# Transposing attention probabilities as two half tiles into two banks, in stages 0 and 1 of a decoder on one core

**Profile.** How to read it: one execution, slowest core, us unless ns; L and a number is a source line. 1 busy time by engine, 2 the same in 40 slices (tenths; PEclk the granted TensorE clock), 3 DMA queues, 4 the chain that set the end, 5 groups by cost and what they waited for, 6 DMA issues and landing times. The chain is left out here.

```text
span 4637.3 us, 73215 instructions
## 1 busy us (share of the span) xinstructions
PE 4078.8 (88%) x20812; PEld 2584.7 (56%) x20812; DVE 2407.1 (52%) x6402; ACT 1780.5 (38%) x4369; POOL 1229.8 (27%) x2211
## 2 busy tenths in 40 slices
PE   7999999989988878788778999996899999699998
PEld 5666666655554546566564555543333333577877
DVE  4445454455546556555544665653566764434343
ACT  4444444444434431111104666663355555211111
POOL 2222222233324324233224655553000000000000
PEclk9999999989999989889887998987799999899999
DMA  1000000011001010000001101101544441000000
GB/s 63 14 14 14 14 14 7 9 35 44 24 17 34 17 41 1 27 14 14 27 13 36 34 25 28 33 24 43 171 101 120 103 119 43 21 27 14 26 15 14
DMA packets 132764, 168.69 MB, mean 36 GB/s; under 512 B 20852, under 2 KB 95348, under 8 KB 131700
## 3 DMA queue, kind: packets, MB, share of 16 engines
q1 hardware_dynamic: 132600, 166.92, 12.6%
HBM read 114.91 MB, written 51.38 MB: 36 GB/s over the span
## 5 line engine op out<-in xcount | busy, mean ns | idle before, releaser
L344 POOL TENSOR_SCALAR arena<-arena 128x512 f32<-128x512 f32 (+3 forms) x800 | 464.6, 583 | 1192.2 <-DVE arena L457 1125.8
L436 ACT ACTIVATE arena<-bank,arena 128x512 f32<-128x512 f32 (+3 forms) x768 | 439.9, 578 | 298.0 <-DVE arena L453 293.8
L453 DVE TENSOR_REDUCE arena<-bank 128x1 f32<-128x512 f32 (+3 forms) x768 | 415.9, 547 | 214.4 <-PE bank L379 133.2
L1397 DVE TENSOR_REDUCE arena<-bank 128x1 f32<-128x512 f32 x512 | 339.7, 688 | 205.5 <-PE bank L1170 200.2
L389 PE MATMUL bank<-consts,arena 128*128 128x128 f32 x2304 | 367.8, 287 | 77.4 <-POOL arena L344 72.7
L227 POOL TENSOR_TENSOR small<-small,consts 128x4 f32<-128x4 f32 x48 | 48.8, 1016 | 1453.8 <-DVE small L207 1440.9
L1324 ACT ACTIVATE arena<-bank 128x512 f32<-128x512 f32 x512 | 295.8, 597 | 286.2 <-PE bank L1181 272.3
L375 PE MATMUL bank<-arena 64*128 64x512 f32 (+3 forms) x1536 | 393.2, 536 | 9.5 <-ACT arena L436 7.6
L389 PEld LDWEIGHTS bank<-consts,arena 128*128 128x128 f32 x2304 | 247.0, 142 | 225.1 <-issue 120.2
L1587 PE MATMUL bank<-experts_parts 128*128 128x512 f32 x1440 | 352.5, 395 | 15.2 <-DVE experts_parts L1709 14.4
L156 ACT ACTIVATE arena<-bank 128x512 f32<-128x512 f32 (+1 forms) x152 | 90.8, 597 | 645.3 <-PE bank L1850 250.8
(11 more groups left out here) (259 smaller groups left out, 7174.7 us busy)
## 6 DMA issues: line engine op xcount, KB each, us to landing
tokens_after<-result SPq DMA_DIRECT2D x40, 512.0 KB, 3.2
tokens<-tokens_after SPq DMA_DIRECT2D x40, 512.0 KB, 4.1
residual<-tokens_after SPq DMA_DIRECT2D x40, 512.0 KB, 3.9
l1x_q_rows<-arena_parts SPq DMA_DIRECT2D x24, 512.0 KB, 3.8
l1x_k_rows<-arena_parts SPq DMA_DIRECT2D x24, 512.0 KB, 3.8
arena_parts<-l1x_q_rows SPq DMA_DIRECT2D x64, 192.0 KB, 4.6
arena_parts<-l1x_k_rows SPq DMA_DIRECT2D x64, 192.0 KB, 5.0
weights_more<-l1a_inverse_rows SPq DMA_DIRECT2D x128, 64.0 KB, 2.0
```

The costliest lines, as they stand in the source:

```text
L344: nc.gpsimd.tensor_scalar(pr, pr, A.rinv[:, u:u + 1], 1.0, ALU.mult, ALU.mult).then_inc(A.probs_ready, 1)
L436: nc.scalar.activation(A.probs[:, u % P_SLOTS, 0:nk], A.S[u % PAIR_BANKS][:, 0:nk], ACT.Exp, bias=A.negmax[:, u:u + 1], accum_out=A.sums[: ...
L453: nc.vector.tensor_reduce(A.negmax[:, u:u + 1], A.S[u % PAIR_BANKS][:, 0:nk], AX, ALU.max, negate=True).then_inc(A.negmax_ready, 1)
L1397: nc.vector.tensor_reduce(negmax[g % 2][:, qt, column:column + 1], S[turn_of(n)], AX, ALU.max, negate=True).then_inc(max_done, 1)
```

**Timings so far.**

| what | value |
|---|---|
| time, median of 3 runs | 4651.63 us (4645.71 to 4666.01) |
| the profiled execution's own time, and its span | 4639.09 us, 4637.3 us |
| mean granted TensorE clock, as a share of full speed | 0.929 |
| busy share of the span: PE, PEld, DVE, ACT, POOL | 88%, 56%, 52%, 38%, 27% |
| busy in the first 880 us (stage 0): PE, DVE, ACT, POOL | 787.73, 443.23, 382.73, 259.54 us |
| granted clock in the first 880 us | 0.98 |
| one transposing matmul (L389), 128x128, median | 273 ns, 2304 of them, from 51.1 to 1692.4 us |

**Reference program.**

```python
def _L0_attn_ref(resid, W_Q, W_K, W_V, W_out, b_out):      # stage 0: 16 heads of 64, causal
    q = jnp.einsum('bsd,dhe->bshe', resid, W_Q).reshape(batch, seq, 8, 2, 64)
    k = jnp.einsum('bsd,dge->bsge', resid, W_K)
    v = jnp.einsum('bsd,dge->bsge', resid, W_V)
    scores = jnp.einsum('bqgre,bkge->bgrqk', q, k) / jnp.sqrt(jnp.float32(64))
    probs = jax.nn.softmax(jnp.where(causal_mask, jnp.float32(-1000000.0), scores), axis=-1)
    z = jnp.einsum('bgrqk,bkge->bqgre', probs, v).reshape(batch, seq, 16, 64)
    return jnp.einsum('bshe,ehd->bsd', z, W_out) + b_out

def _L0_xattn_ref(x, context, Wq, Wk, Wv, Wout, bout):     # stage 1: 8 heads of 64, all 512 keys
    sim = jnp.einsum('bihd,bjhd->bhij', q, k) * 64 ** (-0.5)
    attn = jax.nn.softmax(sim, axis=-1)
    out = jnp.einsum('bhij,bjhd->bihd', attn, v).reshape(b, n, 512)
    return out @ Wout + bout
...
x = _layernorm(x + _L0_attn_ref(x, ...), axis=-1)
x = _layernorm(x + _L0_xattn_ref(x, ctx_768, ...), axis=-1)
...
```

**Change tried.** In the attentions of stages 0 and 1, each 128x128 transpose is made as two: one reads the upper 64 queries (partitions 0 to 63), one the lower 64, each with a 64x64 corner of the identity as the moving operand. All upper halves of a pair of units go to one bank, side by side, and all lower halves to another. A semaphore for each half replaces the one of the unit. ScalarE copies the upper halves of both units, VectorE the lower ones, each once both units are transposed; the number of copies and their elements stay as they were. The three banks still rotate: TensorE waits for both copies that free a pair's banks ahead of the pair's first transpose. In the causal mask, the second of the two mask products writes 64 columns instead of 128.

```diff
--- before.py
+++ after.py
@@ -376,18 +376,27 @@
         if A.causal:
             rows = slice(64 * j, 64 * j + 64)
             for r in range(2):
-                last = nc.tensor.matmul(S[:, nk - P:nk], A.ident_halves[rows, r, :], A.future_halves[rows, r, :], start=False, stop=(r == 1))
+                last = nc.tensor.matmul(S[:, nk - P + 64 * r:nk], A.ident_halves[rows, r, :], A.future_halves[rows, r, 64 * r:], start=False, stop=(r == 1))
         last.then_inc(A.scores_ready, 1)
 
     def transposes(u):
+
         pe.wait_ge(A.probs_ready, at(b, U, u + 1))
         if u < 2:
             pe.wait_ge(A.y_added, at(b, QT, 0))
-        if u >= 3:
-            pe.wait_ge(A.probsT_copied[(u - 3) % 2], at(b, U // 2, (u - 3) // 2 + 1))
-        for k in range(pair_keys(A, u)):
-            last = nc.tensor.transpose(A.TB[u % 3][:, k * P:(k + 1) * P], A.probs[:, u % P_SLOTS, k * P:(k + 1) * P], A.ident)
-        last.then_inc(A.probsT_ready, 1)
+        if u % 2 == 0:
+            for c in (u - 3, u - 2):
+                if c >= 0:
+                    pe.wait_ge(A.probsT_copied[c % 2], at(b, U // 2, c // 2 + 1))
+        apart(pe, A.passed["pe"])
+        n = pair_keys(A, u)
+        for k in range(n):
+            for half in range(2):
+                rows = slice(64 * half, 64 * half + 64)
+                c0 = 64 * (n * (u % 2) + k)
+                last = nc.tensor.transpose(A.TB[(u - u % 2 + half) % 3][:, c0:c0 + 64], A.probs[rows, u % P_SLOTS, k * P:(k + 1) * P], A.ident[rows, rows])
+                if k == n - 1:
+                    last.then_inc(A.probsT_ready[half], 1)
 
     def values(pair):
         for e in range(2):
@@ -414,13 +423,15 @@
 def pair_copy(nc, eng, A, b, u):
 
     U = QT * A.heads
-    pair, qt, j = pair_unit(u)
+    pair, qt, _ = pair_unit(u)
     n = pair_keys(A, u)
-    eng.wait_ge(A.probsT_ready, at(b, U, u + 1))
+    half = 0 if eng is nc.scalar else 1
+    eng.wait_ge(A.probsT_ready[half], at(b, U, u + 2))
     eng.wait_ge(A.values_done, at(b, A.heads // 2, pair - 1))
-    out = A.probsT[:, pair % 2, j, 0:n, qt * P:(qt + 1) * P]
-    in_ = A.TB[u % 3][:, 0:n * P].rearrange("p (k q) -> p k q", k=n)
-    if j == 0:
+    q0 = qt * P + 64 * half
+    out = A.probsT[:, pair % 2, :, 0:n, q0:q0 + 64]
+    in_ = A.TB[(u + half) % 3][:, 0:2 * n * 64].rearrange("p (j k q) -> p j k q", j=2, k=n)
+    if half == 0:
         nc.scalar.activation(out, in_, ACT.Copy).then_inc(A.probsT_copied[0], 1)
     else:
         nc.vector.tensor_copy(out, in_).then_inc(A.probsT_copied[1], 1)
@@ -432,14 +443,15 @@
     def exps(u):
         nk = pair_keys(A, u) * P
         act.wait_ge(A.negmax_ready, at(b, U, u + 1))
-        act.wait_ge(A.probsT_ready, at(b, U, u - P_SLOTS + 1))
+        for half in range(2):
+            act.wait_ge(A.probsT_ready[half], at(b, U, u - P_SLOTS + 1))
         nc.scalar.activation(A.probs[:, u % P_SLOTS, 0:nk], A.S[u % PAIR_BANKS][:, 0:nk], ACT.Exp,
                              bias=A.negmax[:, u:u + 1], accum_out=A.sums[:, u:u + 1]).then_inc(A.exp_done, 1)
 
     for i in range(U + PAIR_LAG):
         v = i - PAIR_LAG
         if v >= 0 and v % 2 == 0:
-            pair_copy(nc, act, A, b, v)
+            pair_copy(nc, nc.scalar, A, b, v)
         if i < U:
             exps(i)
 
@@ -471,7 +483,7 @@
             rinv(i - 1)
         v = i - PAIR_LAG
         if 0 <= v < U and v % 2 == 1:
-            pair_copy(nc, dve, A, b, v)
+            pair_copy(nc, nc.vector, A, b, v - 1)
         v = i - PAIR_VALUES_LAG - 2
         if v >= 0 and v % (2 * QT) == 0:
             copy_z(v // (2 * QT))
@@ -661,8 +673,8 @@
                 L.heads, L.causal = heads, causal
                 L.scores_ready, L.negmax_ready, L.exp_done, L.rinv_ready = (
                     L.sem(s) for s in ("scores_ready", "negmax_ready", "exp_done", "rinv_ready"))
-                L.probs_ready, L.probsT_ready, L.values_done, L.z_copied = (
-                    L.sem(s) for s in ("probs_ready", "probsT_ready", "values_done", "z_copied"))
+                L.probs_ready, L.values_done, L.z_copied = (L.sem(s) for s in ("probs_ready", "values_done", "z_copied"))
+                L.probsT_ready = [L.sem("upper_probsT_ready"), L.sem("lower_probsT_ready")]
                 L.probsT_copied = [L.sem("probsT_copied_act"), L.sem("probsT_copied_dve")]
                 L.S, L.TB, L.Z = [banks[i][:] for i in range(PAIR_BANKS)], [banks[i][:] for i in range(4, 7)], banks[7][:]
                 L.J = L.TB[0:2]
```

**Forecast.** TensorE was taken to bound where the change acts: of 94 us at most (52 in stage 0, 42 in stage 1), 40 us were counted, all from stage 0, giving 4612 us, between 4555 and 4680 us.

**Outcome.** Run time went up by 1.1%.

The changed kernel takes 4711.64 us (median of 14 runs) where the kernel before takes 4653.43 us (14 runs): a ratio of 1.0112, 95% interval 1.0085 to 1.0139, so it is slower, by 1.1%. The profiled execution has a span of 4708.8 us, 71.5 us above that of before. The mean granted clock of TensorE fell from 0.929 to 0.906 of full speed. In what follows a stage ends with the last result of its layer norm (L215), and a batch row runs from the end of the last product with the values of one row to that of the next. Lines have moved: the transposes are L397 (L389 before), the values L408 (L399), ScalarE's copy L435 (L424), VectorE's copy L437 (L426).

What follows compares the result with a forecast made beforehand.

Steps and rivals of the forecast that it cites:

- the waits for whole pairs: Stages 0 and 1: ScalarE's copy waits for both units of a pair, starting some 0.1 to 0.3 us later; not priced separately.
- The cost of a tile: Transposes of stages 0 and 1: 117 ns falls to about 76 ns, saving 94 us at most over 2304 tiles.
- TensorE bounds: Stages 0 and 1: TensorE, busy about nine tenths of stage 0, sets the pace; 40 us net gain counted.
- longer waits for GpSimd's probabilities: Stages 0 and 1: a faster TensorE waits longer than its 72.7 us for GpSimd's probabilities; nothing net for stage 1.
- 40 of the 52 us of stage 0: Stage 0: most of the 52 us saved in transposes reaches the end, as shorter units leave ScalarE more room.
- ScalarE's pair: Stage 1: ScalarE needs 2.36 us for a pair, more than TensorE's step of 2.08 us, so nothing net there.
- The rival of the forecast: Halves run serially, saving nothing; later copies cost 0.15 us in each of 384 pairs, 58 us; about 4710 us; slower: 0.2.

**Why the prediction was wrong.**

The forecast was 4612 us, faster by 0.9%; measured was 4711.64 us, slower by 1.1% (1.0085 to 1.0139). In short: the work that the half tiles took from TensorE was not what set the pace; it became idle time, the idle TensorE was granted its lower clock for 240 us of stages 0 and 1 instead of 69 (about 44 us of time, an estimate), and the waits for whole pairs cost another 23 us.

- **The cost of a tile was right, and even better.** The forecast took 76 ns for a tile in two halves instead of 117 ns. Measured is 58 ns: 16 halves of a pair take 0.66 us where eight tiles took 1.09. That is 136 us of TensorE's work saved over the 2304 tiles, not 94. The two halves do overlap: one follows the other every 29 ns, while one alone takes 223 ns.
- **"TensorE bounds" was the step that failed.** A busy share of nine tenths was read as a bound. With nothing changed but every second transpose left out (94 us of TensorE's work less), the kernel before became no faster but slower, 1.0054 (1.0025 to 1.0084), and TensorE's wait for GpSimd's probabilities rose from 72.7 to 117.5 us. What the runs point to instead is a loop through all engines (scores, maximum, exponential, reciprocal, scaling, transpose, copy, values), in which each has gaps: in stage 1 the time from one wait of TensorE for the last probabilities of a group of four pairs to the next was 8.07 and 13.65 us before, 8.14 and 13.59 us after, and with GpSimd's scaling taken out of the changed kernel, stages 0 and 1 ended 38 us earlier at the same amount of lower clock. TensorE is a link of this loop: 12 more transposes put ahead of that wait in every group made a row of stage 0 10 us longer (136.6 us against 126.6, both with 6.8 us at the lower clock), nearly the whole of their 8 x 1.4 us. But less work in all tiles did not make the loop faster. The forecast did expect longer waits for GpSimd's probabilities, counted nothing for stage 1, and then counted 40 of the 52 us of stage 0.
- **ScalarE's pair was misread.** The forecast discounted stage 1 because ScalarE needs 2.36 us for a pair, more than TensorE's step of 2.08 us. That sum adds durations that overlap. Back to back, what follows an exponential with its sum starts 0.66 to 0.68 us after it, and an exponential starts 0.50 us after a copy: about 1.84 us for a pair, an estimate. The copies of successive pairs started 2.08 us apart, in TensorE's step. So ScalarE kept up; it could have held back a part of a faster step, but it was not behind already:

```profile
1490.27 0.69 ACT L436 ACTIVATE arena<-bank,arena 128x512 f32<-128x512 f32 x1 [1.68 <-DVE arena L453]
...
1490.95 0.68 ACT L436 ACTIVATE arena<-bank,arena 128x512 f32<-128x512 f32 x1
...
1491.61 0.59 ACT L424 ACTIVATE arena<-bank 128x512 f32<-128x512 f32 x1
...
1499.38 0.60 ACT L424 ACTIVATE arena<-bank 128x512 f32<-128x512 f32 x1
...
1501.46 0.60 ACT L424 ACTIVATE arena<-bank 128x512 f32<-128x512 f32 x1
```

- **The waits for whole pairs had no price of their own in the sum; they cost 23 us.** The forecast saw that a copy now waits for both units of a pair, put this at 0.1 to 0.3 us, and used it only as a reason to count less gain. ScalarE's copy started 0.26 us later in stage 0 and 0.53 us later in stage 1, on average. With these waits alone in the kernel before, stages 0 and 1 ended 23 us later in the profile, and the whole took 1.0065 times as long (1.0026 to 1.0103). At full clock a row of stage 0 took 126.2 us instead of 124.3, a row of stage 1 84.0 instead of 83.0. The changed kernel shows the same waits: the values wait 44.0 us for VectorE's copy (15.2 before), the transposes 31.1 us for ScalarE's (none before).
- **The clock was not in the forecast at all, and it carries half of the loss or more.** With less work and no faster pace, TensorE is idle for 285 us of stages 0 and 1 instead of 187, and the chip granted it the lower of its two levels, 1.2 GHz, for 240 us instead of 69. Priced by batch rows of the changed kernel with the same instructions, 0.23 us for each us at the lower level in stage 0 and 0.3 us in stage 1 (100 us and 70 us more of it), this costs about 23 + 21 = 44 us, nearly the whole loss of 46.7 us in these stages. This is an estimate: with the 0.28 us that a line through 13 runs of the changed kernel gives it is 48 us, and with 0.5 us in stage 1, as in a row before the change, 58 us. It is hardly below 23 us, since the changed kernel ends these stages, in one profile of each, 23 us later than the kernel with the waits alone, with less work for TensorE and 183 us more of the lower clock. That the missing work is what brings the lower clock was tested both ways: leaving out transposes alone raised it from 69 to 137 us, and issuing every half transpose twice in the changed kernel, 138 us of work more, brought it back to 68 us and cost no time that the runs can tell (1.0110, 1.0037 to 1.0184). The waits alone left it at 57 us, and the mask's shorter products alone at 59 us, with the time as it was (1.0010, 0.9980 to 1.0040).
- **The sum.** Lower clock about +44 us, waits +23 us, measured +47 us in stages 0 and 1; what the halves gave back at full clock is then about 20 us of the 136 us that they save, or up to 34 us by the other prices. This last number is a difference of the others and was not run by itself: the halves without the waits for pairs were not tried.
- **The rival of the forecast named almost the measured time, 4710 us, for reasons that are only half true.** It had the halves run one after the other, which they do not, and later copies at 58 us; the waits cost 23 us, and the clock, which it did not name, made up the rest. That its number came so near is luck.

The Trainium skill, "TensorE: Matmul & The Clock Gate", section "What's actually happening", says that the clock is set by how busy TensorE has been lately, and that activity releases the throttle; the trace agrees, with a mean clock of 0.98 before and 0.93 after in both stages, and TensorE idle for 187 and 285 us. The Trainium skill, "TensorE: Matmul & The Clock Gate", section "Part 4: PE-mode transpose", says that a transpose in TensorE's transpose mode does not count as busy in the same way. Whether these transposes ran in that mode the trace does not say; it lists them as matmuls. The runs here differ from a reading by which transposes do not matter to the clock: transposes were all that was added or left out when the lower clock went from 240 to 68 us and from 69 to 137 us. By that reading neither would have moved the clock.

Open: why the lower clock is uneven over the rows of stage 0 in the changed kernel (6.8 to 34.1 us a row, with the same instructions), and whether the 25 us by which stages 2 to 5 were longer in its profile are more than chance, since their code is the same and six other profiles ranged over 44 us there; and what the half tiles give with the old waits.

**What to carry to other kernels.**

A busy share of 90% does not show a bound: before work is taken from an engine, look at whether the steps between its recurring waits shrink when that work is simply left out, which is one cheap run. On TensorE, work taken away where something else sets the pace can cost time, because the idle engine is granted the lower clock and the products that matter then run slower: here transposes left out, and nothing else, made the kernel 0.54% slower. When one semaphore is made to stand for two units, price the later release by itself; here it was 0.65%. And durations that overlap must not be added: count from start to start.

**What was not expected of the hardware.**

- Two transposes on 64 rows each, to two banks, cost 58 ns together at full clock, one 128x128 transpose 117 ns. Each half has its own load of 64 rows by 128, so these follow each other every 29 ns too, faster than the 38 ns read from the four loads of the scores.
- 4608 more half transposes, 138 us of work, did not lengthen stages 0 and 1 (1750.2 us against 1758.4, one profile of each), while the time at the lower level fell from 240 to 68 us.
- The same instructions of a batch row took 126.6 to 133.0 us in one execution, at mean clocks of 0.97 and 0.87, with TensorE's busy time going from 106.65 to 116.58 us.
